# The gate's logits from stationary weights in four column groups, and the routing's one-hot arrays in bf16, eight pairs at a time

## The diff under test

In `gate` the weights are widened to 32 columns (24 of them zero) and are the stationary operand; the four tiles of a chunk go to four groups of 32 output rows in one 128 by 128 PSUM tile. ScalarE copies it to SBUF, TensorE turns it back one chunk later, and ScalarE keeps the 8 columns of each group. VectorE zeroes the weights' tile before the DMA fills it. In `route` the one-hot arrays are bf16 and made for eight pairs by one instruction each, in two buffers. The token's number is no longer in the low array: ScalarE scales the high array once by the lane and once by 128 times the tile's number, and TensorE adds both products. The loops are unrolled.

```diff
--- before.py
+++ after.py
@@ -1280,12 +1280,17 @@
 
     with ExitStack() as ctx:
         sb, pm, sem = alloc(nc, ctx, tag)
-        gw = sb("gw", [128, HALVES, EXPERTS], F32)
+        gw = sb("gw", [128, HALVES, 32], F32)
+        cols = [sb(f"cols{s}", [128, 128], F32) for s in range(2)]
         gb = sb("gb", [128, EXPERTS], F32)
         rows = [sb(f"rows{s}", [128, CHUNK, DIM], F32) for s in range(2)]
         rows_t = [sb(f"rows_t{s}", [128, HALVES, 512], F32) for s in range(2)]
         ps_t = [pm(f"ps_t{s}", [128, HALVES, 512], F32) for s in range(2)]
-        ps_g = [pm(f"ps_g{s}", [128, CHUNK, EXPERTS], F32) for s in range(2)]
+        ps_c = [pm(f"ps_c{s}", [128, 128], F32) for s in range(2)]
+        ps_g = [pm(f"ps_g{s}", [128, 128], F32) for s in range(2)]
+        zeroed = sem("zeroed")
+        scored = sem("scored")
+        kept_cols = sem("kept_cols")
         w_in, b_in = sem("w_in"), sem("b_in")
         normed = sem("normed")
         turned = sem("turned")
@@ -1309,8 +1314,9 @@
         def _(sp):
             for s in range(2):
                 nc.sync.nop().then_inc(rows_stored[s], 16)
+            sp.wait_ge(zeroed, 1)
             for k in range(HALVES):
-                sp.dma_start(gw[:, k, :], gate_w[k * 128:(k + 1) * 128, :]).then_inc(w_in, 16)
+                sp.dma_start(gw[:, k, 0:EXPERTS], gate_w[k * 128:(k + 1) * 128, :]).then_inc(w_in, 16)
             sp.dma_start(gb[:], gate_b.unsqueeze(0).to_broadcast([128, EXPERTS])).then_inc(b_in, 16)
             view = rows_out.rearrange("(t p) d -> p t d", p=128)
 
@@ -1334,6 +1340,7 @@
                                             mean[:, bass.ds(t, 1)], rstd[:, bass.ds(t, 1)], ALU.subtract, ALU.mult
                                             ).then_inc(normed, 1)
 
+            nc.vector.memset(gw[:], 0.0).then_inc(zeroed, 1)
             every_chunk(dve, step)
             dve.wait_ge(b_in, 16)
             dve.wait_ge(kept, CH + 2)
@@ -1355,17 +1362,27 @@
                                                 rows[b.slot][:, j, f * 128:(f + 1) * 128], ident[:])
                 m.then_inc(turned, 1)
 
+            def turn_logits(b):
+
+                pe.wait_ge(kept_cols, b.n + 3)
+                pe.wait_ge(kept, b.n + 1)
+                nc.tensor.transpose(ps_g[b.slot][:], cols[b.slot][:], ident[:]).then_inc(done, 1)
+
             def step(b, last):
                 if not last:
                     turn_rows(b.ahead(1))
                 s = b.slot
                 pe.wait_ge(copied, b.n + 3)
-                pe.wait_ge(kept, b.n + 1)
-                for j in range(CHUNK):
-                    for k in range(HALVES):
-                        m = nc.tensor.matmul(ps_g[s][:, j, :], rows_t[s][:, k, j * 128:(j + 1) * 128], gw[:, k, :],
+                pe.wait_ge(kept_cols, b.n + 1)
+                for k in range(HALVES):
+                    for j in range(CHUNK):
+                        m = nc.tensor.matmul(ps_c[s][32 * j:32 * j + 32, :], gw[:, k, :], rows_t[s][:, k, j * 128:(j + 1) * 128],
                                              start=k == 0, stop=k == HALVES - 1)
-                m.then_inc(done, 1)
+                m.then_inc(scored, 1)
+                if not b.first:
+                    turn_logits(b.ahead(-1))
+                if last:
+                    turn_logits(b)
 
             turn_rows(Turn(2, 0, 0))
             every_chunk(pe, step)
@@ -1374,16 +1391,26 @@
         def _(act):
             nc.scalar.nop().then_inc(copied, 2)
             nc.scalar.nop().then_inc(kept, 2)
+            nc.scalar.nop().then_inc(kept_cols, 2)
 
             def copy_rows(b):
                 act.wait_ge(turned, b.n + 3)
                 nc.scalar.copy(rows_t[b.slot][:], ps_t[b.slot][:]).then_inc(copied, 1)
 
+            def keep_logits(b):
+                act.wait_ge(done, b.n + 1)
+                nc.scalar.copy(logits[:, bass.ds(b.n * CHUNK, CHUNK), :],
+                               ps_g[b.slot][:].rearrange("p (j e) -> p j e", e=32)[:, :, 0:EXPERTS]).then_inc(kept, 1)
+
             def step(b, last):
                 if not last:
                     copy_rows(b.ahead(1))
-                act.wait_ge(done, b.n + 1)
-                nc.scalar.copy(logits[:, bass.ds(b.n * CHUNK, CHUNK), :], ps_g[b.slot][:]).then_inc(kept, 1)
+                act.wait_ge(scored, b.n + 1)
+                nc.scalar.copy(cols[b.slot][:], ps_c[b.slot][:]).then_inc(kept_cols, 1)
+                if not b.first:
+                    keep_logits(b.ahead(-1))
+                if last:
+                    keep_logits(b)
 
             copy_rows(Turn(2, 0, 0))
             every_chunk(act, step)
@@ -1408,8 +1435,9 @@
         best = [sb(f"best{k}", [128, TILES], F32) for k in range(2)]
         slot_f = [sb(f"slot_f{k}", [128, TILES], F32) for k in range(2)]
         part_i = sb("part_i", [128, TILES, 2], I32)
-        low = sb("low", [128, TILES, 2], F32)
-        high = sb("high", [128, TILES, 2], F32)
+        low = sb("low", [128, TILES * 2], BF16)
+        high = sb("high", [128, TILES * 2], BF16)
+        place = sb("place", [128, 128], BF16)
         ones = sb("ones", [128, 128], F32)
         before = sb("before", [128, 128], F32)
         fill = sb("fill", [128, EXPERTS, FILLS], F32)
@@ -1423,15 +1451,18 @@
         expert = sb("expert", [128, BLOCKS], F32)
         lane = sb("lane", [128, 1], F32)
         column = sb("column", [128, 128], F32)
-        token = sb("token", [128, TILES], F32)
         AT_ONCE = 4
-        low_hot = [sb(f"low_hot{s}", [128, 128], F32) for s in range(2 * AT_ONCE)]
-        high_hot = [sb(f"high_hot{s}", [128, NS], F32) for s in range(2 * AT_ONCE)]
+        GROUP = 2 * AT_ONCE
+        GROUPS = TILES // AT_ONCE
+        low_hot = [sb(f"low_hot{s}", [128, GROUP, 128], BF16) for s in range(2)]
+        high_hot = [sb(f"high_hot{s}", [128, GROUP, NS], BF16) for s in range(2)]
+        lane_hot = [sb(f"lane_hot{s}", [128, GROUP, NS], BF16) for s in range(2)]
+        tile_hot = [sb(f"tile_hot{s}", [128, GROUP, NS], BF16) for s in range(2)]
         ps_rank = pm("ps_rank", E3, F32)
         ps_total = pm("ps_total", E3, F32)
         ps_slot = pm("ps_slot", [128, NS], F32)
-        consts, chained, exp_done, counted, hot, used, made = (
-            sem(n) for n in ("consts", "chained", "exp_done", "counted", "hot", "used", "made"))
+        consts, chained, exp_done, counted, low_made, high_made, scaled, used = (
+            sem(n) for n in ("consts", "chained", "exp_done", "counted", "low_made", "high_made", "scaled", "used"))
         block = ctx.enter_context(nc.Block())
         marks = {}
 
@@ -1450,16 +1481,16 @@
             nc.gpsimd.memset(block_no[:, BLOCKS - 1, :], float(PARTS_MAX - 1)).then_inc(consts, 1)
             nc.gpsimd.iota(lane[:], pattern=[[0, 1]], base=0, channel_multiplier=1, **io).then_inc(consts, 1)
             nc.gpsimd.iota(column[:], pattern=[[1, 128]], base=0, channel_multiplier=0, **io).then_inc(consts, 1)
-            nc.gpsimd.iota(token[:], pattern=[[128, TILES]], base=0, channel_multiplier=1, **io).then_inc(consts, 1)
 
         @block.vector
         def _(dve):
-            dve.wait_ge(consts, 9)
+            dve.wait_ge(consts, 8)
             chain = Chain(dve, chained)
             do = chain.step
             v = nc.vector
             wide = lambda x: x[:].unsqueeze(2).to_broadcast(E3)
             do(v.memset(ones[:], 1.0))
+            do(v.tensor_copy(place[:], column[:]))
             do(v.tensor_scalar(before[:], column[:], lane[:], None, ALU.is_gt))
 
             do(v.tensor_reduce(top[:], logits[:], AX.X, ALU.max))
@@ -1531,45 +1562,51 @@
             do(v.tensor_scalar(block_rows[:], expert[:], lane[:], None, ALU.add))
 
             do(v.tensor_scalar(part_i[:], slots[:], 7, None, ALU.logical_shift_right))
-            do(v.tensor_copy(high[:], part_i[:]))
+            do(v.tensor_copy(high[:], part_i[:].rearrange("p t k -> p (t k)")))
             do(v.tensor_scalar(part_i[:], slots[:], 127, None, ALU.bitwise_and))
-            do(v.tensor_copy(low[:], part_i[:]))
-
-            with dve.Fori(0, TILES // AT_ONCE) as i:
-                for u in range(2 * AT_ONCE):
-                    t, k = i * AT_ONCE + u // 2, u % 2
-                    dve.wait_ge(used, i * (2 * AT_ONCE) + u + 1)
-                    v.tensor_scalar(low_hot[u][:], column[:], low[:, bass.ds(t, 1), k], token[:, bass.ds(t, 1)],
-                                    ALU.is_equal, ALU.mult).then_inc(hot, 1)
-                    v.tensor_scalar(high_hot[u][:], column[:, 0:NS], high[:, bass.ds(t, 1), k], None,
-                                    ALU.is_equal).then_inc(hot, 1)
-            dve.wait_ge(used, 2 * TILES + 2 * AT_ONCE)
+            do(v.tensor_copy(low[:], part_i[:].rearrange("p t k -> p (t k)")))
+
+            for i in range(GROUPS):
+                if i >= 2:
+                    dve.wait_ge(used, i - 1)
+                of = slice(i * GROUP, (i + 1) * GROUP)
```

(37 more changed lines are left out.)

## What the kernel has to compute

```python
def _L0_ffn_ref(x, gate_w, gate_b, up_w, up_b, gp_w, gp_b, down_w, down_b):
    E, K = 8, 2
    xf = x.reshape(-1, dim)          # 4096 x 256, after a layer norm
    scores = jax.nn.softmax(xf @ gate_w.T + gate_b, axis=-1)
    top_w, top_idx = lax.top_k(scores, K)
    top_w = top_w / (top_w.sum(-1, keepdims=True) + 1e-20)
    comb = jnp.zeros((N, E), xf.dtype).at[jnp.arange(N)[:, None], top_idx].add(top_w)
    ...
    # for each expert e: y += comb[:, e] * ((silu((xf@gw.T+gb) * (xf@uw.T+ub))) @ dw.T + db)
```

## Baseline

| what | us |
|---|---|
| median of 3 runs | 4344.9 (4344.08 to 4345.63) |
| profiled execution, its own time | 4345.83 |
| profiled execution, span | 4344.1 |
| gate: first turn of rows to the bias added | 1620.51 to 1661.6 |
| routing: first constant to last arithmetic | 1662.61 to 1730.5 |
| routing's loop of one-hot arrays, first to last matmul | 1692.0 to 1729.8 |
| experts: first gather issued | 1732.75 |
| granted TensorE clock, 1623 to 1734 | 0.50 |
| granted TensorE clock, 1755 to 1830 | 1.00 |

### Its profile

The page is one execution under the profiler, slowest core; times in us unless marked ns, Lnnn a source line. Parts: engine busy times, 40 slices in busy tenths (PEclk is TensorE's granted clock), DMA queues, the critical chain, the costliest instruction groups (busy, mean ns, idle before and its releaser), DMA issues. The chain is left out here.

```text
span 4344.1 us, 88211 instructions
## 1 busy us (share of the span) xinstructions
PE 4017.8 (92%) x34676; PEld 1883.7 (43%) x34676; DVE 3251.8 (75%) x4059; ACT 2706.4 (62%) x5251; POOL 435.5 (10%) x793
## 2 busy tenths in 40 slices
PE   7789999999999976999999567999999999998898
PEld 5323333333333346788888332333333333333565
DVE  6789999999999835222222477999999999993998
ACT  4368888888888840333333225888888888885111
POOL 4000000000000000111111420000000000000000
PEclk9789999999999995999999788999999999999999
DMA  3311111111111020555555331111111111101000
GB/s 108 101 50 38 35 43 36 38 41 33 42 39 34 23 66 30 215 196 197 195 197 196 93 120 47 36 45 37 40 44 34 44 42 35 46 21 54 10 13 16
DMA packets 171178, 296.64 MB, mean 68 GB/s; under 512 B 74467, under 2 KB 126646, under 8 KB 165334
## 3 DMA queue, kind: packets, MB, share of 16 engines
q1 hardware_dynamic: 156118, 155.55, 12.2%
q0 software_dynamic: 14720, 136.33, 8.8%
HBM read 238.66 MB, written 52.30 MB: 67 GB/s over the span
## 5 line engine op out<-in xcount | busy, mean ns | idle before, releaser
L1115 DVE TENSOR_REDUCE A_tile_max<-A_ps_max 128x1 f32<-128x1024 f32 x1024 | 1204.7, 1218 | 125.6 <-PE A_ps_max L926 96.4
L1115 DVE TENSOR_REDUCE B_tile_max<-B_ps_max 128x1 f32<-128x1024 f32 x1024 | 1204.6, 1218 | 124.9 <-PE B_ps_max L926 98.1
L1093 ACT ACTIVATE B_probs<-B_ps_s 128x512 f32<-128x512 f32 x2048 | 1110.2, 596 | 200.0 <-PE B_ps_s L944 178.1
L1093 ACT ACTIVATE A_probs<-A_ps_s 128x512 f32<-128x512 f32 x2048 | 1110.2, 596 | 199.7 <-PE A_ps_s L944 177.8
L944 PE MATMUL B_ps_s<-B_q_rows,B_k_rows 105*32 105x512 bf16 x8192 | 628.6, 382 | 17.8 <-ACT B_probs L1093 10.3
L944 PE MATMUL A_ps_s<-A_q_rows,A_k_rows 99*32 99x512 bf16 x8192 | 628.6, 382 | 16.8 <-ACT A_probs L1093 10.3
L958 PE MATMUL B_ps_o<-B_probs,B_v_ones 128*32 128x512 f32 x4096 | 533.1, 595 | 10.1 <-ACT B_out_t L1099 6.9
L958 PE MATMUL A_ps_o<-A_probs,A_v_ones 128*32 128x512 f32 x4096 | 533.1, 595 | 10.1 <-ACT A_out_t L1099 7.3
L1760 DVE SCALAR_TENSOR_TENSOR Me_prod<-Me_ps_h,Me_wts,Me_gated 128x256 f32<-128x256 f32 (+3 forms) x301 | 130.6, 438 | 523.4 <-ACT Me_gated L1730 505.3
L924 PE MATMUL B_ps_max<-B_k_rows,B_q_rows 54*128 54x512 bf16 x1024 | 397.2, 433 | 37.5 <-DVE B_tile_max L1115 34.6
L924 PE MATMUL A_ps_max<-A_k_rows,A_q_rows 48*128 48x512 bf16 x1024 | 400.4, 437 | 30.8 <-DVE A_tile_max L1115 25.5
(11 more groups left out here) (339 smaller groups left out, 3410.8 us busy)
## 6 DMA issues: line engine op xcount, KB each, us to landing
A_q_rows<-A_parts_q SPq DMA_DIRECT2D x128, 64.0 KB
A_k_rows<-A_parts_k SPq DMA_DIRECT2D x64, 128.0 KB
A_spread<-A_all_inv SPq DMA_DIRECT2D x128, 64.0 KB, 2.0
B_q_rows<-B_parts_q SPq DMA_DIRECT2D x128, 64.0 KB
B_k_rows<-B_parts_k SPq DMA_DIRECT2D x64, 128.0 KB
B_spread<-B_all_inv SPq DMA_DIRECT2D x128, 64.0 KB, 2.0
M_slot_out<-Me_outs SPq DMA_DIRECT2D x28, 256.0 KB
A_parts_q<-A_low_half SPq DMA_DIRECT2D x24, 256.0 KB, 2.6
```

The lines of the kernel that those rows point to most:

```text
L1093: nc.scalar.activation(probs[:, n % PROBS, :], ps_s[bank_turn(h, n) % 3][:], ACT.Exp, scale=scale).then_inc(exp_done, 1)
L1115: nc.vector.tensor_reduce(tile_max[:, h.slot % 2, n // QB, n % QB // MW:n % QB // MW + 1], ps_max[p % 2][:].rearrange("p a n -> p (a n)"), ...
```

## Timing with the edit

Change in run time: -0.86%.

The kernel takes 4307.55 us (median of 4 runs, 4306.27 to 4310.31) where the kernel before takes 4345.26 us (median of 4): 37.7 us less, a ratio of 0.9914 with a 95% interval of 0.9897 to 0.9932. The profiled execution took 4308.54 us and its span is 4306.8 us.

A forecast was written before the change was run, and what follows sets the result against it. Gate was taken as bound by TensorE at clock 0.50, then by row stores, and routing's loop by three engines of nearly 2 us a group. Gate's 10 us and the loop's 18 us sum to 28 us less: 4317 us, range 4309 to 4327.

The forecast's parts named there:

- the gains reach the end in full: Gate and routing, 1620.5 to 1730.3 us: nothing else overlaps them, so what they lose shifts the end one for one.
- forecast 10 us: Gate stage: 11 us less over seven or eight chunks, minus 1.3 us, gives 10 us less.
- floor: Gate's row stores: next limit after TensorE, 3.4 us a chunk, from a row slot free again after 6.85 us for two chunks.
- this 3.5 us a chunk: Gate: a chunk falls from 5.0 us to about 3.5 over seven or eight chunks, 11 us less.
- the 1.3 us that the forecast took off: Gate: cost of the later weights and the longer tail, 1.3 us against the 11 us gain.
- The forecast's overlap of the column groups: Gate matmuls: groups overlap over fourfold, read from attention's 595 ns length and 130 ns busy; gate part put at 1.2 us.
- forecast 18 us: Routing's loop: eight groups with filling and emptying take 20 us in place of 38, so 18 us less.
- three engines at nearly 2 us a group: Routing's loop: VectorE about 0.75 and 1.2 us, ScalarE 0.65 and 1.1, TensorE about 2 at the low clock.
- the 2.2 us a group: Routing's loop: three engines of nearly 2 us with two buffers give 2.2 us for each group of eight pairs.
- The slower case: Gate groups run serially; routing's pairs pass three engines in turn, 48 us in all; ends about 4356 us; slower chance 0.02.

## Review

### Why the kernel is 37.7 us faster, and why 28 were forecast

**The cause.** Gate and routing run alone, one after the other, and every microsecond they lose comes off the end: 16.5 us in the gate stage, 22.3 us in routing's loop, 1.2 us given back between them. From the experts' first gather to the last layer's norm the kernel took 2284.1 us in both traces. That the gains reach the end in full was forecast, and the new gate with the old routing, 17.0 us faster than the kernel before, shows it. In the gate TensorE set the pace, at half clock; its work for a chunk fell from 5.0 us to 1.7 by a clock twice as fast and by shorter records together. The clock alone gives 15.6 us of the 16.5, as the old form with its 8 columns padded to 128 shows; what the shorter records give without it is only an estimate, below. In the loop VectorE makes the arrays of a pair in 0.23 us and not 0.61, and TensorE multiplies them in bf16 at 0.06 us a matmul and not at 0.21 a record; with only one of the two the loop took 21.6 or 29.8 us in place of 16.6.

**The gate: forecast 10 us, measured 16.5.** The forecast had TensorE at 1.2 GHz all through the stage, needing 3.2 us a chunk in place of 5.0, and above that a floor of 3.4 to 3.5 us for seven or eight chunks, set by the row stores. The term of the sum that failed is this 3.5 us a chunk: from the first gate record to the end of the logits the eight chunks took 20.2 us, 2.5 each, where they had taken 37.1.

First, the clock: while the gate's records moved 8 columns each, the granted clock stayed at 0.50 (1.2 GHz) for 37 us in which TensorE was never idle for long; with records that move 128 columns it rose to 1.0 (2.4 GHz) 7 us into the stage and averaged 0.81. A kernel that changes only the width, the old form with its 8 columns padded to 128 by zeros, ran that part of the stage at 0.98 and took 27.5 us for the stage, 15.6 of the 16.5 us. So the clock alone was enough for nearly all of the gain, and the column groups were not needed: with four groups replaced by one, at a mean clock of 0.89, the new form still took 31.8 us. The reverse was not run. At the low clock a chunk of the new form needed 3.2 us (1.9 for the turns, 1.0 for the gate records, 0.3 for the turn back), as forecast, against 5.0 of the old form, so the shorter records save time there too; in the kernel after the two savings overlap.

Second, the floor: 6.85 us for the refill of one row buffer was a single reading of before. After, the starts of VectorE's third to eighth chunk lie 14.8 us apart, 3.0 us a chunk and not 3.4, and it rules only those five steps: the first two chunks find free buffers, and TensorE drains the last ones in 1.7 us or less each.

How the 6.5 us of the miss divide between clock and floor isn't settled. Three kernels with the same new gate ran it at a mean clock of 0.71, 0.81 and 0.87 and took 26.3, 26.6 and 25.4 us, which speaks for the floor, but none ran it wholly at 0.50. An estimate from the rows at that clock: after the first gate record TensorE still has six chunks to turn and eight to multiply and turn back, 6 times 1.9 plus 8 times 1.3 us, 21.8 us, where 20.2 were measured. So without the higher clock the stage would have gained 14.9 us at most, and at least 1.6 us of the miss would be the clock's. A smaller part is the 1.3 us that the forecast took off for later weights and a longer tail: the first gate record came 5.8 us after the start of the stage, where it had come after 5.5.

The forecast's overlap of the column groups was read too high. It divided 595 ns, the length of a record, by 130 ns of busy time each, and took over fourfold for the groups' doing; but records overlap within one group too (with one group they last 273 ns and start 0.12 us apart), and four groups against one measured threefold. The price it led to, 1.2 us for sixteen records at the low clock, was close all the same: 1.08 us.

The Trainium skill, TensorE: Matmul & The Clock Gate, section Part 1, describes the two clock levels, 1.2 and 2.4 GHz, and says that activity releases the lower one. The trace agrees on the levels. It differs where activity is read as busy time: TensorE was busy for 36.9 of 37.0 us with 8-column records between its turns and stayed at the lower.

**The loop: forecast 18 us, measured 22.3.** The forecast put three engines at nearly 2 us a group, and 2.2 us with their hand-offs. VectorE was as forecast: 0.75 and 1.22 us, 1.85 a group with their overlap. ScalarE was near it, 0.77 and 0.94 us. TensorE was mis-sized: sixteen bf16 matmuls take 1.1 us at a clock of 0.50, not 2. The term that failed is the 2.2 us a group: no hand-off was paid, VectorE never waited in the loop, and the loop runs at VectorE's own pace, eight times 1.85 us and 1.8 us for the last group's ScalarE and TensorE work, 16.6 us where 20 were forecast. That is 3.4 us of the 4.3; the other 0.9 is in the length before, 38.9 us where the forecast counted 38 from first to last matmul.

The Trainium skill, TensorE: Matmul & The Clock Gate, section Weight-path perf modes, says that fast weight load is on where the weights have 128 columns and the type isn't FP32. The trace is in line with it: at the same clock of 0.50 the bf16 matmuls with 128-column loads start 0.06 us apart, the f32 records 0.21. How much of that gap is the load and how much the multiplying was not separated.

The loop before had one limit behind another, and the change lifts both. VectorE set the pace with 0.61 us a pair (38.9 us for 64 pairs): 0.55 us for its two instructions and about 0.4 us at each turn of the code's loop of eight pairs. The profile puts that gap down to TensorE (2.6 us in seven gaps), but the instruction behind it waits only for the first product of the turn before, which had started 4 us earlier; so the gap is more likely the loop's own, which no run shows. TensorE counted as busy for 36.8 of the 38.9 us, as its records last 454 ns and overlap, but it was not the limit: with f32 arrays made eight pairs at a time, so that they were ready in time, the loop took 29.8 us, and TensorE's 128 f32 records filled 27.1 of them at 0.21 us each. With bf16 arrays and two products, but VectorE making one pair at a time, it took 21.6 us. Both together: 16.6. The larger part, 17.3 us, comes without batching, and each half alone is worth something, which I had not expected when I ran them. Both of those kernels also have the unrolled loop and VectorE instructions that no longer multiply, so the type and the batching are not the only causes in these numbers; what the unrolling is worth was not measured.

VectorE did not gain from bf16 in the batched form: an instruction that writes 1024 elements takes 1218 ns into a bf16 array as into an f32 one, with bf16 operands in both. The Trainium skill, VectorE: DVE Perf Modes, section What auto-detection actually checks, asks for 16-bit types and step ±1 in every tensor before a two-source operation goes faster; the digits are spread with step 0 here, and the trace agrees. In the short form, with a per-partition scalar, 128 bf16 elements took 238 ns where the f32 form with its second operation took 346; the type and the dropped operation were not separated.

**Between them: 1.2 us given back, not forecast.** The change puts a second wait in front of ScalarE's Exp, and the load of Exp's table (1.28 us) then starts only when z is ready, where it used to run during the constants. With that wait moved behind the Exp, VectorE's wait fell from 1.90 to 0.56 us and this part of routing from 31.0 to 29.7 us. The copy of the column numbers to bf16 (0.23 us) is about made up for by GpSimd's dropped constant (0.15 us).

**The slower case** that the forecast named, column groups one after another and each group of pairs passing three engines in turn, did not come about: sixteen gate records took 0.65 us with four groups and 1.93 us with one, and in the loop VectorE never waited.

### What to carry to other kernels

Read the granted clock of a stretch before costing what is in it: the gate kept TensorE busy with very narrow matmuls and sat at half clock, and there a quick test is to widen the moving operand with zeros, an edit of a few lines that gave 15.4 us where the rewritten gate gave 17.0. Where one engine paces a loop and another keeps step with it, take each one's time from a stretch in which it doesn't wait: the spacing in the loop is that of the slower one, and the other can count as busy for 95% of the loop all the same. After adding a wait to ScalarE, look where the table load went.

### What the runs showed of the hardware

- More work was faster: f32 records that load 128 and move 128 columns ran one every 0.11 us at a granted clock of 0.98, while records that load 128 and move 8 ran one every 0.21 us at 0.50 for the 37 us that they lasted (in both, a third of the records are the turns, which move 128).
- Sixteen f32 records of 32 loaded and 128 moving columns took 0.65 us in four column groups and 1.93 us in one, both at 2.4 GHz: threefold, not fourfold.
- A bf16 matmul with a 128-column load started every 0.06 us at a clock of 0.50, against 0.21 us for an f32 record with the same load.
- A second semaphore wait ahead of an activation moved its 1.28 us table load from beside the constants to behind the wait.
